# Gated cross-attention on one core: two probability tiles turned back to back, the squares' sums behind the second pair

**Trace summary.** How to read it: one execution, slowest core, us unless ns; L and a number is a source line. 1 busy time by engine, 2 the same in 40 slices (tenths; PEclk the granted TensorE clock), 3 DMA queues, 4 the chain that set the end, 5 groups by cost and what they waited for, 6 DMA issues and landing times.

```text
span 1794.4 us, 26253 instructions
## 1 busy us (share of the span) xinstructions
PE 1712.7 (95%) x9312; PEld 1513.2 (84%) x9312; DVE 1160.0 (65%) x2074; ACT 890.3 (50%) x1655; POOL 729.6 (41%) x584
## 2 busy tenths in 40 slices
PE   7998898999999998999999999999998999999996
PEld 6787777678888868899999999999997889999994
DVE  6777776677777741666666666666666664455646
ACT  4444443445444431566666666666655654434321
POOL 1443343233434320566666666666655551000000
PEclk9999999999999999999999999999999999999999
DMA  4556667735556655244434444444343555655522
GB/s 188 160 169 187 203 190 209 222 109 176 153 176 159 156 191 170 86 127 121 122 122 122 122 127 127 127 127 123 120 144 120 192 196 171 220 201 212 186 102 65
DMA packets 215318, 278.13 MB, mean 155 GB/s; under 512 B 51620, under 2 KB 187620, under 8 KB 209684
## 3 DMA queue, kind: packets, MB, share of 16 engines
q1 hardware_dynamic: 214612, 269.90, 48.6%
q10 hardware_dynamic: 576, 6.55, 1.0%
HBM read 189.77 MB, written 86.64 MB: 154 GB/s over the span
## 4 chain that ended last, share of the span: by engine, by line
PE 77%; DVE 8%; DMA 5%; issue 4%; ACT 4%; POOL 1%; SPq 1%; DVEq 0%; ACTq 0%; POOLq 0%
PE bank L757 23%; PE bank L759 22%; PE bank L758 22%; PE bank L895 5%; PE bank L862 2%; DMA kvr<-ctxT 1%; DVE a_lo L1444 1%; PE bank L791 1%; DMA kvr<-xnT_d 1%; POOL rk L699 1%; DVE mx L1654 1%; PE bank L1047 1%; DMA at_raw<-at_d 1%; DMA kT<-kT_d 1%; DVE wo_lo L1674 1%
## 5 line engine op out<-in xcount | busy, mean ns | idle before, releaser
L739 POOL TENSOR_SCALAR pr<-pr,rr 100x461 f32<-100x461 f32 x256 | 383.4, 1504 | 304.6 <-DVE rr L1669 304.6
L757 PE MATMUL bank<-w_hi,a_hi 128*128 128x512 f32 (+1 forms) x856 | 344.1, 402 | 24.4 <-ACT cb L1170 12.7
L759 PE MATMUL bank<-w_hi,a_lo 128*128 128x512 f32 (+1 forms) x856 | 337.1, 394 | 0.0
L758 PE MATMUL bank<-w_lo,a_hi 128*128 128x512 f32 (+1 forms) x856 | 336.8, 393 | 0.0
L1297 ACT ACTIVATE pr<-bank,nm,rq 100x461 f32<-100x461 f32 x256 | 188.8, 737 | 114.3 <-DVE nm L1660 109.6
L1654 DVE TENSOR_REDUCE mx<-bank 100x1 f32<-100x461 f32 x256 | 160.3, 626 | 98.7 <-PE bank L759 97.5
L757 PEld LDWEIGHTS bank<-w_hi,a_hi 128*128 128x128 f32 (+1 forms) x856 | 159.2, 186 | 66.1 <-ACT cb L1170 16.3
L757 PE MATMUL bank<-xT_hi,wq_hi 128*128 128x400 f32 x512 | 202.7, 396 | 7.2 <-issue 7.2
L759 PEld LDWEIGHTS bank<-w_hi,a_lo 128*128 128x128 f32 (+1 forms) x856 | 159.1, 186 | 38.8
L757 PE MATMUL bank<-at_hi,wo_hi 128*128 128x400 f32 x512 | 183.2, 358 | 6.6 <-DVE at_lo L1685 3.8
L758 PEld LDWEIGHTS bank<-w_lo,a_hi 128*128 128x128 f32 (+1 forms) x856 | 159.6, 186 | 35.2
(11 more groups left out here) (133 smaller groups left out, 3497.0 us busy)
## 6 DMA issues: line engine op xcount, KB each, us to landing
wo_raw<-Wo SPq DMA_DIRECT2D x32, 1024.0 KB, 5.0
kT_d<-kst SPq DMA_DIRECT2D x56, 512.0 KB, 5.0
v_d<-vst SPq DMA_DIRECT2D x56, 512.0 KB
at_raw<-at_d SPq DMA_DIRECT2D x32, 800.0 KB, 7.3
kT<-kT_d SPq DMA_DIRECT2D x64, 361.0 KB, 4.6
kvr<-ctxT SPq DMA_DIRECT2D x21, 1024.0 KB, 7.7
wq_raw<-Wq SPq DMA_DIRECT2D x32, 512.0 KB, 6.0
vv<-v_d SPq DMA_DIRECT2D x64, 240.0 KB
```

The costliest lines, as they stand in the source:

```text
L739: pool.tensor_scalar(pr[0:NQ, u % 2, i], pr[0:NQ, u % 2, i], rr[0:NQ, i:i + 1], None, ALU.mult).then_inc(p_done, 1)
L757: pe.matmul(o, lh, rh, start=start, stop=False, skip_group_check=more)
L758: pe.matmul(o, lh, rl, start=False, stop=False, skip_group_check=more)
L759: return pe.matmul(o, ll, rh, start=False, stop=stop, skip_group_check=more)
```

**Old kernel.**

- time, median of 3 runs: 1796.39 us (1794.64 to 1796.64)
- the profiled execution: time, span: 1796.19 us, 1794.4 us
- PE busy: 1712.7 us, 95% of the span
- DVE, ACT, POOL busy: 1160.0, 890.3, 729.6 us
- chain that ended last: PE 77%, DVE 8%, DMA 5%, issue 4%, ACT 4%
- stretch 900 to 1000 us (units beside query blocks): PE busy 100.00 of 100.00 us, DVE 68.11, ACT 63.80, POOL 62.72, granted clock 1.00
- transposes of probabilities (line 895): 1024, mean 254 ns from start to modelled end

**Computes.**

```python
kv = concatenate([context, latents], axis=1)              # 361 + 100 = 461 rows
q = rms_norm((latents @ Wq).reshape(8, 100, 32, 128), q_norm_w)
k = rms_norm((kv @ Wk).reshape(8, 461, 8, 128), k_norm_w)
v = (kv @ Wv).reshape(8, 461, 8, 128)
scores = einsum('bhgqd,bhkd->bhgqk', qg, k) / sqrt(128)
probs = softmax(scores)
out = einsum('bhgqk,bhkd->bhgqd', probs, v) @ Wo
x = x + tanh(g_xattn) * out                               # latents = layernorm(x)
x = x + tanh(g_ffn) * ffn(layernorm(x))                   # router, top 2 of 8 experts of rank 16
```

**Patch.** In the first 55 units, tile 1 is turned directly behind tile 0, and tile 3 directly behind tile 2; the sums of squares move from behind `c_(4)` to directly behind tile 3. The fourth score product now comes ahead of the values of tile 1. The same instructions are issued, in another order; no other engine's program changes.

```diff
                 scores(u, 0)
                 if u >= 1:
                     turn_probs(u - 1, 0)
+                    turn_probs(u - 1, 1)
                 c_(0)
                 scores(u, 1)
-                if u >= 1:
-                    turn_probs(u - 1, 1)
                 c_(1)
                 if u >= 1:
                     values(u - 1, 0)
                 scores(u, 2)
                 if u >= 1:
                     turn_probs(u - 1, 2)
+                    turn_probs(u - 1, 3)
+                if u + AHEAD - 1 < 2 * H:
+                    squares(u + AHEAD - 1)
                 c_(2)
+                scores(u, 3)
                 if u >= 1:
                     values(u - 1, 1)
-                scores(u, 3)
-                if u >= 1:
-                    turn_probs(u - 1, 3)
                 c_(3)
                 if u >= 1:
                     values(u - 1, 2)
                 c_(4)
-                if u + AHEAD - 1 < 2 * H:
-                    squares(u + AHEAD - 1)
                 c_(5)
                 if u >= 1:
                     values(u - 1, 3)
```

**Estimate beforehand.** The prediction took TensorE as the bound in the first 55 units and counted three joints a unit at 0.03 us, 3 x 54 x 0.03 = 5 us saved. It forecast 1791.5 us, range 1783 to 1797 us.

**Outcome.** New time over old: 0.9969, so close to no change.

The changed kernel took 1791.08 us (median of 11 runs, 1787.74 to 1795.6); the kernel before, in runs beside it, took 1796.25 us (11 runs, 1793.71 to 1801.76). The ratio is 0.9969, 95% interval 0.9956 to 0.9982: 0.31% faster, about 5.2 us. The middle lies beyond 0.2%; the near end of the interval, 0.18%, does not.

A forecast was written before the change was run, and what follows sets the result against it.

The forecast's parts named there:

- TensorE sets the pace there, and nothing waits anew: First 55 units: TensorE busy throughout the stretch read, named waits 5.4 us, and new waits should not eat the gain.
- The slower case: Each unit: tile 1's split slips by 0.6 us, tile 3 waits 0.1 us or more; 1801 us; slower given 0.09.
- A return is paid in the second pass, but most of that is given back: Query passes behind plain fp32: each return costs about 0.09 us, of which 0.03 us is won per joint.
- The sum: First-stage units: three joints at 0.03 us each, 3 x 54 x 0.03 = 5 us won.
- joints: In a unit, three places where a return from plain fp32 to fp32r goes (five returns become two), 0.03 us each.
- the claim that only the joints count: First 55 units: no instruction goes away, only the order's cost can be won, all 5 us counted from three joints.

**Why the prediction was right, and where one step of it missed.**

The main cause of the 5 us is that TensorE goes back from plain fp32 (turned tiles, sums of squares) to the fp32r products twice in a unit instead of five times, and each return that goes saves it 0.023 to 0.028 us. That makes 0.077 us of the 0.110 us by which the distance from one unit to the next fell, from 11.480 to 11.370 us. The kernel was forecast at 1791.5 us and took 1791.08 us. Step by step:

**TensorE sets the pace there, and nothing waits anew: right.** In 100 us of the units it was busy for 100.00 us before and after, and its waits on split probabilities in the stage were 5.4 us both times. Tile 3 was forecast to find tile 1 split 0.5 us earlier. After the change that split ended at 905.66 + 0.55 = 906.21 us, and tile 3, behind four transposes of 0.086 us, came at about 906.27 + 0.35 = 906.62 us: 0.4 us to spare. In three units less was left, 0.08 us at the least. The slower case, a wait in every unit, did not arise.

**A return is paid in the second pass, but most of that is given back: right in kind, and a little too large in size.** The second pass behind turned tiles or squares starts about 0.27 us after the first instead of 0.185, in all eight kernels measured. If that were the whole price, three returns fewer would have saved 0.25 us a unit; the change without the move of the squares, two returns fewer, would then have reached 11.31 us from unit to unit, and it stood at 11.39. The reason is in the distances inside a row of plain fp32. The last transpose of a row is followed by a product after 0.028 us (0.048 in the tile of 121 rows), and another transpose would follow it after 0.086 us (0.106). So where two rows become one, 0.058 us is given back, and a slow pass, 0.084 us longer than another, goes. The first pair takes 0.690 us where its tiles apart took 0.633, the second 0.630 where they took 0.575. Net, the first pair saved 0.026 us, the second 0.028, and the squares behind tile 3 another 0.023 (tile 3 and the squares 0.061 us longer together, 0.084 less in the pass behind). The forecast was 0.03 for each, with the squares priced like a tile. Taking apart what stood together says the same: with the four sums of squares of a unit each behind another product, each return added cost 0.023 us by the distances around it, though only 0.011 us from unit to unit.

The weight loads show what a return is. In a run of fp32r products a pass's weights begin to load 0.18 us before it starts, when the pass before it starts (907.88 and 908.06 us). Behind the squares the first pass's load began at 907.58, 0.03 us ahead of its product, and the second pass began at 907.88, when its own load of 0.19 us from 907.69 was done. So the first product starts early, and the second one pays: its load starts 0.08 us behind the first product's start (907.69 against 907.61) instead of together with it. This is read from the rows; no run changed the loads themselves. The Trainium skill, "TensorE: Matmul & The Clock Gate", in "Part 2: What happens when you issue a matmul", says that the engine pulls a weight load ahead of the matmul that is still running, when the row groups don't conflict or the load goes to the background weight buffer. The trace agrees inside the run of fp32r products, and behind the squares it shows the load only 0.03 us ahead.

**The sum: right in total, short in its parts.** Forecast were 3 x 54 x 0.03 = 5 us, all from joints. The joints measured 0.026 + 0.028 + 0.023 = 0.077 us a unit, 52 x 0.077 = 4.0 us between the second and the 54th unit, where 5.72 us were won. The step that missed is the claim that only the joints count. The other 0.033 us of a unit stands at no joint: query, values and score passes that the change doesn't touch stand 0.0002 to 0.0015 us closer together. About 0.02 us of it goes with the fourth scores ahead of the values of tile 1, which the forecast weighed for waits alone: 11.463 instead of 11.480 us from unit to unit when only they were moved, and 11.390 instead of 11.413 when they were moved in the kernel with pairs. The last 0.01 us goes with no piece of the change. Why these passes run closer in one order than in another was not found, so that the place itself does it is not shown. That the total came out within 0.4 us is in part luck: joints a little cheaper than forecast, and this looseness on top of them. It came to some 0.035 us a unit with the squares taken apart, more than one joint, so a single joint's price is better read from the distances around it than from the time of the unit.

**What the forecast could not see in the page** is the part that is run-to-run: the span of the fastest execution, the profiled one, was 8.45 us below that of the profiled one of before, and 1.96 us of that had been won before the first unit, where the two programs are the same.

**What to carry to other kernels.**

Where TensorE is busy throughout, pieces in plain fp32 (transposes, small sums) among fp32r products are worth putting together, but price the joint as a sum of distances: the slow pass behind it, less what the joined piece gives up by no longer being followed early. Here that turned 0.084 us a joint into 0.023 to 0.028, and the whole change won a third of a per cent of the kernel. Before pieces are moved, see that the tile that now comes earlier still finds its buffer free; 0.4 us to spare in most units, 0.08 in one, was enough here. For effects this small, measure the repeated distance of the loop in a trace; it resolved 0.02 us where single times spread over several microseconds. Take its mean over an even number of units, as it can take turns between two values, and read a cause from the distances inside the unit: moves without any joint shifted the whole by 0.02 us too.

**What the runs showed of the hardware that was not expected.**

The order inside a run of plain fp32 matters: squares ahead of the pair of tiles 2 and 3 take 1.30 us with it, behind the pair 1.34 us, and from unit to unit 11.337 us stood against 11.370. The eight transposes of that pair take 0.63 us to the next fp32r product when they stand behind score products, 0.66 us behind sums of squares, and 0.69 us when sums follow them.

A row of sums of squares is short at its start, as a row of transposes is short at its end: the first instruction is followed after 0.03 us and each later one after 0.088 us. So one sum alone (two instructions) takes 0.117 us to the next product, and four together take 0.645 to 0.649.

The pace of unchanged products (query passes not behind plain fp32 from 0.1852 to 0.1858 us on the mean of a kernel, values passes from 0.1824 to 0.1847) depends a little on the order of the unit although no wait shows. With the pairs, and with the squares taken apart, the distance from unit to unit also takes turns between two values 0.03 to 0.06 us apart (11.35 and 11.39 after the change); in the other three kernels it stays within 0.01 us. Both stay open.
